# Moving the projection, key and mixing products to other slots of a fully interleaved transformer block

**Profile.** How to read it: one execution, slowest core, us unless ns; L and a number is a source line. 1 busy time by engine, 2 the same in 40 slices (tenths; PEclk the granted TensorE clock), 3 DMA queues, 4 the chain that set the end, 5 groups by cost and what they waited for, 6 DMA issues and landing times.

```text
span 741.3 us, 12129 instructions
## 1 busy us (share of the span) xinstructions
PE 667.2 (90%) x3914; PEld 327.4 (44%) x3914; DVE 358.8 (48%) x748; ACT 303.7 (41%) x480; POOL 319.3 (43%) x436
## 2 busy tenths in 40 slices
PE   7787778887887888888799999999999999999995
PEld 6554444444443333343344444444444444444442
DVE  3866857776656666676546553332223221232222
ACT  3363555565644544456444443133312342133401
POOL 4594557765673343356426334123321332233321
PEclk9999999999999999999999999999999999999998
DMA  9243533332233112254202300000001000000001
GB/s 207 58 123 105 130 88 87 100 91 77 80 88 86 52 51 58 74 157 135 66 15 69 88 15 1 28 29 0 0 0 58 0 0 0 28 28 0 0 0 57
DMA packets 55627, 43.19 MB, mean 58 GB/s; under 512 B 31201, under 2 KB 45601, under 8 KB 55585
## 3 DMA queue, kind: packets, MB, share of 16 engines
q1 hardware_dynamic: 51072, 36.19, 17.5%
q0 software_dynamic: 3232, 6.29, 2.9%
q10 hardware_dynamic: 1280, 0.16, 0.2%
HBM read 26.77 MB, written 12.71 MB: 53 GB/s over the span
## 4 chain that ended last, share of the span: by engine, by line
PE 79%; DVE 9%; ACT 5%; issue 4%; POOL 1%; DMA 1%; SPq 0%; ACTq 0%; DVEq 0%; POOLq 0%
PE PS L1260 29%; PE PS L1284 15%; PE PS L1227 10%; PE PS L1239 8%; PE PS L1183 4%; PE PS L1111 3%; PE PS L1135 2%; DVE rowmax L907 2%; PE PS L1201 1%; PE PS L1185 1%; DVE REG_W L852 1%; PE PS L1204 1%; ACT REG_P L666 1%; ACT REG_W L647 1%; PE PS L1210 1%
## 5 line engine op out<-in xcount | busy, mean ns | idle before, releaser
L1260 PE MATMUL PS<-OT,REG_W 128*128 (+1 forms) x1024 | 225.6, 379 | 0.0
L666 ACT ACTIVATE REG_P<-PS,kscale 128x512 f32<-128x512 f32 x160 | 107.6, 688 | 125.2 <-PE PS L1205 72.7
L1260 PEld LDWEIGHTS PS<-OT,REG_W 128*128 (+1 forms) x1024 | 99.9, 98 | 124.6 <-issue 9.7
L907 DVE TENSOR_REDUCE rowmax<-PS 128x1 f32<-128x512 f32 (+3 forms) x176 | 109.3, 633 | 68.6 <-PE PS L1185 67.9
L555 POOL TENSOR_TENSOR REG_P<-STK,REG_P 128x512 f32 (+1 forms) x64 | 74.0, 1156 | 112.0 <-ACT REG_P L697 112.0
L511 POOL TENSOR_SCALAR_AFFINE_SELECT REG_P<-REG_P 128x256 f32<-128x256 f32 (+1 forms) x160 | 58.8, 369 | 118.5 <-ACT REG_P L666 118.2
L1011 DVE SCALAR_TENSOR_TENSOR STK<-PS,sup,STK 128x512 f32<-128x512 f32 x64 | 47.9, 749 | 123.2 <-PE PS L1260 116.0
L1239 PE MATMUL PS<-WoT,OT 128*128 128x512 f32 x128 | 72.1, 660 | 9.7 <-DVE REG_W L852 7.4
L697 ACT ACTIVATE REG_P<-STK 128x512 f32 (+1 forms) x64 | 40.2, 628 | 93.9 <-DVE STK L1011 93.9
L1183 PE MATMUL PS<-STK 96*128 96x512 f16 (+3 forms) x256 | 66.4, 311 | 13.0 <-DVE rowmax L907 10.2
L1284 PE MATMUL PS<-REG_P 128*128 128x512 f16 x256 | 57.9, 379 | 0.0
(11 more groups left out here) (154 smaller groups left out, 835.8 us busy)
## 6 DMA issues: line engine op xcount, KB each, us to landing
REG_W<-in_L_attn_x SPq DMA_DIRECT2D x32, 256.0 KB, 2.9
STK<-SX SPq DMA_DIRECT2D x48, 128.0 KB, 3.0
STK<-SK SPq DMA_DIRECT2D x48, 128.0 KB, 3.4
SX<-REG_W SPq DMA_DIRECT2D x16, 256.0 KB, 3.3
SK<-REG_W SPq DMA_DIRECT2D x16, 256.0 KB, 2.5
out_x<-WoT SPq DMA_DIRECT2D x16, 256.0 KB, 2.0
REG_W<-in_L_ffn_w_gate POOLq DMA_DIRECT2D x4, 512.0 KB, 3.6
REG_W<-in_L_ffn_w_up POOLq DMA_DIRECT2D x4, 512.0 KB, 3.8
```

Source lines behind the costliest of these rows:

```text
L666: act.activation(prob[:, n % 2, k, :], bank(2 + v % 2), ACT.Exp, scale=kscale[:, 2:3])\
L907: dve.tensor_reduce(rowmax[:, n % 2, heads[0]:heads[-1] + 1, s], PS[:, u % 2, 0:len(heads) * w].rearrange("p (i c) -> p i c", c=w), AX.X, ...
L1260: last = pe.matmul(bank(2 * m + u).rearrange("p (s t) -> p s t", t=P), w_gu[:, m, k, bass.ds(i * P, P)], x2T[:, bass.ds(c * GROUPS + k, 1) ...
```

**Old kernel.**

| | before |
|---|---|
| median of 3 runs | 745.28 us (742.54 to 747.17) |
| the profiled execution's own time | 743.02 us |
| its span in the profile | 741.3 us |
| TensorE (PE) busy | 667.2 us (90%) |
| VectorE (DVE) busy | 358.8 us (48%) |
| ScalarE (ACT) busy | 303.7 us (41%) |
| GpSimd (POOL) busy | 319.3 us (43%) |
| share of PE in the chain that ended last | 79% |
| mean granted TensorE clock | 0.979 |

**Computes.**

```python
x = x + _layernorm(attn(_layernorm(x)))
x = x + _layernorm(ffn(_layernorm(x)))

# attn, per head (HD = 32, L = 128)
c = einsum('bhsd,hld->bhsl', xh, Wdkv)
c = (c - mu) * rsqrt(var + 1e-05) * ln_g + ln_b
absorbed = einsum('hij,hlj->hil', Wq, Wuk)
q_lat = einsum('bhsd,hdl->bhsl', xh, absorbed)
scores = einsum('bhsl,bhtl->bhst', q_lat, c) / sqrt(L)
w = softmax(where(causal_mask, scores, -inf))
v = einsum('bhsl,hld->bhsd', c, Wuv)
oh = einsum('bhsd,hed->bhse', einsum('bhst,bhtd->bhsd', w, v), Wo_h)
out = oh.transpose(0, 2, 1, 3).reshape(B, S, E) @ Wo.T + bo

# ffn, hidden 512, inner 2048
fuse = silu((x @ w_gate) * s_gate) * ((x @ w_up) * s_up)
out = (fuse @ w_down) * s_down
```

**Patch.** Stages of the projection are put into later slots of the 11, the two readers of the keys move to the next round's slots 0 and 1, the sums move one or two slots earlier (first burst 25 to 23, second 31 to 30) with their copy-out (33 to 32), and the mixing tiles are moved by one to three slots, with their first sum one slot later. No operation is added, removed or resized.

```diff
-B_AT, C_AT, EVAC_AT = 17, ((0, 25), (1, 31), (3, 31), (2, 31)), 33
+B_AT, C_AT, EVAC_AT = 17, ((0, 23), (1, 30), (3, 30), (2, 30)), 32
...
-MIX_AT = [110 + 11 * t for t in range(7)] + [184, 187, 191, 195, 199, 205, 209, 213, 217]
+MIX_AT = [113 + 11 * t for t in range(7)] + [186, 190, 193, 196, 199, 205, 209, 213, 217]
...
 # SyncE
-                                  (1, LEAD + 1, negmax_in), (1, 7, store_k), (2, 7, load_stack)])
+                                  (1, LEAD + 1, negmax_in), (2, 7, store_k), (3, 7, load_stack)])
 # GpSimd
-                projection(slot, [(3, 0, since(EARLY, x_scale)), (4, 2, since(EARLY_LOW, x_low)), (7, 2, inverse),
-                                  (8, 2, scaled_x), (9, 5, value)])
+                projection(slot, [(3, 0, since(EARLY, x_scale)), (4, 2, since(EARLY_LOW, x_low)), (8, 2, inverse),
+                                  (9, 2, scaled_x), (10, 5, value)])
 # ScalarE
-                projection(slot, [(1, 1, since(1, ln)), (4, 2, value_raw), (6, 1, since(1, xT)), (7, 1, since(1, x_high)),
-                                  (8, 3, scaled_xT), (10, 6, key_high), (10, 2, leftovers)])
+                projection(slot, [(1, 1, since(1, ln)), (0, 7, key_high), (6, 2, value_raw), (8, 1, since(1, xT)),
+                                  (9, 1, since(1, x_high)), (9, 3, scaled_xT), (10, 2, leftovers)])
 # VectorE
-                                  (1, 0, since(EARLY, x_aggregate)), (2, 0, since(EARLY, x_var_eps)), (3, 2, product),
-                                  (4, 2, variance), (5, 2, var_eps)])
-                projection(slot, [(8, 1, lambda t: x_low(t) if t < EARLY_LOW else None), (9, 2, leftovers), (10, 6, key_low)])
+                                  (1, 0, since(EARLY, x_aggregate)), (2, 0, since(EARLY, x_var_eps)), (1, 7, key_low), (5, 2, product),
+                                  (6, 2, variance), (6, 2, var_eps)])
+                projection(slot, [(8, 1, lambda t: x_low(t) if t < EARLY_LOW else None), (9, 2, leftovers)])
...
-                mixing(slot, [(3, y), (3, y_bn), (4, y_aggregate), (4, y_var_eps), (6, y_mean_shift), (7, x1_sum),
+                mixing(slot, [(4, y), (4, y_bn), (4, y_aggregate), (4, y_var_eps), (6, y_mean_shift), (7, x1_sum),
 # TensorE
-                projection(slot, [(1, 2, gram_values), (2, 2, leftovers), (5, 1, since(1, xln_T)), (7, 3, scaled_T), (9, 6, keys)])
+                projection(slot, [(3, 2, gram_values), (4, 2, leftovers), (7, 1, since(1, xln_T)), (8, 3, scaled_T), (10, 6, keys)])
```

**Forecast.** TensorE was taken to set the pace, 41.75 of 50 us busy against 33.92 for VectorE. Waits of 17.5 us removed and 7 given back made about 10 us less: 735 us, range 725 to 744.

**Outcome.** Run time went down by 2.7%.

| | before | after |
|---|---|---|
| median of 4 runs | 745.02 us (742.54 to 747.17) | 724.05 us (719.97 to 728.49) |
| ratio, 95% interval | 1 | 0.973 (0.9701 to 0.9758) |
| span of the profiled execution | 741.3 us | 723.1 us |
| TensorE busy | 667.2 us | 660.6 us |
| TensorE idle (span less busy) | 74.1 us | 62.5 us |

The kernel is 2.7% faster, about twice what was forecast. Of the 18.2 us between the two spans 11.6 are less idle time of TensorE and 6.6 are less busy time, although the instructions are the same. The medians lie 21.0 us apart, 2.8 us more than the two profiled executions.

What follows compares the result with a forecast made beforehand.

Steps and rivals of the forecast that it cites:

- the 17.5 us of waits behind the low half of the keys: Bank 6 waits before gram products (10.1 us) and mixing products (7.4 us); nearly all predicted to go.
- waits were the only price: First projections to last mixing products: 17.5 us of waits removed, 7 given back, about 10 us less.
- the waits for row maxima would grow by 3 us: VectorE's fuller slot 10 and a faster TensorE were to raise 10.2 us of these waits by 3.
- VectorE's pile-up around slot 10: Four stages meeting there; strongest adverse case: scores stall over 1 us per quad, about 750 us; slower by over 1%: 0.06.
- the bursts as a side matter: For many quads, sums stand between the keys' readers at 0 and 1 and next bank users at 3; no separate size.
- The unchanged distances: Other slot distances do not grow; gram to transpose stays at four slots.
- Behind the raw values: Gram to transpose, still four slots apart: the 7.9 us of waits mostly stays.
- Before the keys: Transposed scaled tile read at 9 behind the large burst, keys at 10: 4.5 us of waits may grow by 2.
- The tail: Last mixing tiles three slots apart instead of four: 2 us added for a product waiting for the sum just before it.

**Why the prediction had the direction right and half of the gain.**

The main cause of the gain: TensorE no longer stands still in the rounds of 11 slots behind two things that VectorE does late, the reading of the keys' bank and the row maxima, and because it does not stand still its clock stays at 2.4 GHz. In the stage where mixing runs beside the quads, 116.95 us became 100.54: 10.2 us less idle time, and 6.2 us less busy time for the same products, with the granted clock at 1.00 instead of 0.94. In the projection stage 150.04 us became 141.79 (6.6 less idle, 1.6 less busy).

The forecast was 735 us from 745, with a range of 725 to 744; measured were 724.05 us, just beyond its lower end.

- **That nearly all of the 17.5 us of waits behind the low half of the keys would go was right.** Waits behind the low half of the keys fell from 10.1 us to none before the gram products and from 7.4 to 0.8 us before the output products. A fifth wait of the same kind (1.69 us before the first mixing tile, shown without a releaser; the product started 0.1 us after VectorE's subtraction) went as well and had not been counted.
- **The step that failed is that waits were the only price.** The forecast summed waits alone: 17.5 less 7, so 10 us. What was left out is the clock, in both directions: TensorE was busy for 7.9 us less in the projection and mixing stages, where its clock rose from 0.99 and 0.94 to 1.00, and 3.9 us more in the tail, where it fell to 0.95. The start was 2.6 us less busy at a clock of 0.93 for 0.95; that part stays open. The kernel before showed the price beforehand: rounds with the same wait took 18.50 us without and 20.18 us with a stretch at half clock behind it, and the window of its mixing stage has a clock of 0.94.
- **That the idle time brings the low clock was tried directly.** With seven products of no use put into each of the five waits before the output products of the kernel before, the output products started as late as before, the low stretches vanished, the stage fell from 116.95 to 109.55 us and the kernel from 743.47 to 738.89 us. The Trainium skill's "TensorE: Matmul & The Clock Gate" (section "A second HAM failure mode: psum-queue depth-cycling") says of one kernel that frequent short idles between groups of matmuls make the clock swing between its two levels; this trace agrees, with four low stretches behind five waits of at most 1.85 us. The same page (section "Terms") puts the price at the time spent low times (1 - K/N), K/N being the share of the clock's pulses that pass, here a half. A mean clock of 0.94 over 116.95 us means 14.0 us at half clock, so by that rule 7.0 us, an estimate; the products put into the waits gave 7.4.
- **The sum of idle time came out near by luck.** It fell by 11.6 us (74.1 to 62.5) where 10 were forecast, but its parts did not match: 16.8 less in the projection and mixing stages, 4.6 more in the tail and 0.7 more in the start. Those two stages gave 24.7 us in all, and the mis-sized tail hid a part of it.
- **That the waits for row maxima would grow by 3 us was wrong in this kernel, and too little in its neighbours.** They went from 10.2 to 8.7 us. The prediction saw VectorE's pile-up around slot 10, but not what the first, short burst of sums over keys does there. At its new slot it gives TensorE 1.9 us of work that needs nothing from VectorE, just while VectorE catches up (this is read from the timelines; that the burst's slot decides was tried). With this burst alone put back by two slots the kernel took 752.8 us; with both bursts back 747.87 us; with the mixing moved and nothing else 757.88 us, row maxima holding TensorE for 18.0 us in the mixing stage instead of 5.7. The prediction treated the bursts as a side matter, and they are the condition for the rest.
- **No part is worth its share alone.** The bursts alone on the kernel before took 746.23 us (743.65 before), the mixing alone 757.88 (743.47 before), everything but the bursts 747.87 (743.47 before), and only all together 724.05 (745.02 before). A gain cannot be split among the parts here: the moved mixing tiles removed the output products' waits and brought longer ones for row maxima. The projection's part alone was not run.
- **The unchanged distances were judged well.** Behind the raw values 7.9 became 7.8 us. Before the keys 4.5 became 3.5, where 2 more had been feared. New and not foreseen are 6.0 us of shifted scores waiting for the exponentials (2.6 before, in another form of the same products).
- **The tail was mis-sized: 2 us were forecast, 8.5 measured** (117.70 to 126.16 us, 4.6 more idle and 3.9 more busy, at a clock of 0.95 for 0.99). In one place there an output product started 0.1 us after the sum that frees its bank, and that sum stood on VectorE behind the second normalisation of the tile before. In every kernel with the new list of mixing slots (one had only its last nine) this stage took 120.6 to 126.2 us, in the others 117.7 to 119.8. That VectorE's order there is the reason was only read from the timeline, not tried.

The timelines of TensorE and of VectorE in the tail of the kernel after:

```profile
341.79 1.10 PE L1239 MATMUL PS<-WoT,OT 128*128 128x512 f32 x2 [3.53 <-issue]
```

```profile
339.97 1.12 DVE L1004 TENSOR_SCALAR REG_W<-V,small 128x512 f32<-128x512 f32 x1
341.01 0.68 DVE L948 TENSOR_TENSOR REG_W<-PS,bo_all 128x512 f32<-128x512 f32 x1
```

**What to carry to other kernels.**

Where TensorE sets the pace in a fixed order of work, price a wait by what the rounds with and without it take, and look at the granted clock behind it: here 1.85 us of idle time cost another 1.7 us at half clock. Find the moment in each round at which another engine is behind, and put there the products that need nothing from it; the short burst two slots later cost 28.7 us of 724. Move such pieces together and try the combination, since two of the parts tried here were, alone, slower than no change (by 1.7% and 0.5%).

**What was unexpected of the hardware.**

- The lower clock does not need a long pause. It came behind four of five waits of 1.7 to 1.85 us, and with the short burst of sums put back it came five times in the projection stage (mean granted clock 0.95), in which no wait for row maxima was over 0.9 us, and no wait of any kind over 1.3; there several short waits followed each other closely. It did not come behind the gram products' single waits of 1.2 us between 90 and 220 us of the kernel before. How the length alone decides stays open: one wait of 1.85 us had no low stretch behind it.
- Products whose result nobody reads can make a kernel faster: 35 of them, in five waits, took 4.6 us off 743.5.
- The mean clock of the whole run hides this. It was 0.979 before and 0.98 after, because the kernel after loses in its tail and start (0.95 and 0.93) what it gains in the mixing stage; only the stages show it.
- Runs of one and the same kernel differ by the clock too: the kernel after took 719.97 us at a mean clock of 0.991 and 728.49 us at 0.978. Each stage time here is of one execution.
